# Moving one correction, the addition onto VS, from GpSimd's program to VectorE's

### Which function is being tuned?

```python
e = jnp.stack([tbl_0[ids[:, 0]], ..., tbl_31[ids[:, 31]]], axis=1)      # 512 x 32 x 32
x, res = e, []
for W in (W0, W1):                                                      # 1024 x 128, 4096 x 128
    z = jnp.einsum('bhd,bmd->bhmd', e, x).reshape(b, n * x.shape[1], k)
    x = jnp.einsum('bpd,pj->bjd', z, W)
    res.append(x)
z = jnp.sum(jnp.concatenate(res, axis=1), axis=-1)                      # 512 x 256
h = jnp.concatenate([z, dense_ctx], axis=1)
h = jnp.maximum(h @ W_top1 + b_top1, 0.0)
h = jnp.maximum(h @ W_top2 + b_top2, 0.0)
y = h @ W_top3
```

### Which lines change?

The addition of corrS onto VS leaves GpSimd's program, with its three waits. VectorE does it in tile 0, after the additions onto VX and VO, and waits for `squares_act` first; it has waited for both kinds of correction loads by then. TensorE's wait on `v_squares` stays.

```diff
@@ gpsimd, after the 32 gathers of a tile
-                if t == 1:
-                    pool.wait_ge(squares_act, QTR // WPB)
-                    pool.wait_ge(corrX_loaded[0], 16 * LOADS_HALF)
-                    pool.wait_ge(corrO_loaded, 16 * 4 * LOADS_QUARTER)
-                    nc.gpsimd.tensor_tensor(VS[:, :, :], VS[:, :, :], corrS[:, :, :], ALU.add).then_inc(v_squares, 1)
@@ vector
+            def correct_squares():
+
+                dve.wait_ge(squares_act, QTR // WPB)
+                nc.vector.tensor_tensor(VS[:, :, :], VS[:, :, :], corrS[:, :, :], ALU.add).then_inc(v_squares, 1)
@@ vector, end of tile 0
                     correct_x(1, 1)
                     correct_own(0)
                     correct_own(1)
+                    correct_squares()
```

### What did one profiled run look like?

The page is one execution under the profiler, slowest core; times in us unless marked ns, Lnnn a source line. Parts: engine busy times, 40 slices in busy tenths (PEclk is TensorE's granted clock), DMA queues, the critical chain, the costliest instruction groups (busy, mean ns, idle before and its releaser), DMA issues.

```text
span 285.7 us, 5670 instructions
## 1 busy us (share of the span) xinstructions
PE 220.9 (77%) x2332; PEld 187.4 (66%) x2332; DVE 147.2 (52%) x217; ACT 170.3 (60%) x363; POOL 166.1 (58%) x133
## 2 busy tenths in 40 slices
PE   2999970894857372799949996894999399859996
PEld 2433410884847272798839995783999288749995
DVE  2872403579182326999914039992220789803001
ACT  2366662899943000399997129999630699977002
POOL 4777877788797306898777779887777000000000
PEclk9999995597886857599998999997799989969999
DMA  6999984655422530000000000000000000000000
GB/s 167 279 260 278 281 230 103 150 182 133 124 105 96 153 120 25 9 0 12 12 15 16 14 14 0 7 7 14 12 15 14 2 0 0 0 0 0 0 0 0
DMA packets 29857, 20.33 MB, mean 71 GB/s; under 512 B 4449, under 2 KB 28641, under 8 KB 29362
## 3 DMA queue, kind: packets, MB, share of 16 engines
q1 hardware_dynamic: 25746, 18.03, 22.2%
q0 software_dynamic: 4096, 2.11, 4.4%
HBM read 11.74 MB, written 8.39 MB: 70 GB/s over the span
## 4 chain that ended last, share of the span: by engine, by line
POOL 43%; SPq 16%; issue 12%; PE 12%; DMA 8%; ACT 7%; DVE 2%; POOLq 0%
POOL emb L340 42%; SPq L268 8%; DMA corrS<-cross_scratch_quarter 5%; PE pair L628 3%; PE acc L676 3%; SPq L296 2%; SPq L291 2%; ACT T L385 2%; SPq L280 2%; SPq L243 2%; DMA emb<-tbl_in,idx 2%; POOL VS L348 2%; ACT E L360 1%; PE acc L688 1%; ACT T L387 1%
## 5 line engine op out<-in xcount | busy, mean ns | idle before, releaser
L340 POOL DMA_INDIRECT emb<-tbl_in,idx x128 | 161.5, 1262 | 41.1 <-issue 38.5
L628 PE MATMUL pair<-E,z 128*128 128x128 f32 x512 | 75.8, 309 | 36.9 <-ACT T L388 19.4
L628 PEld LDWEIGHTS pair<-E,z 128*128 128x128 f32 x512 | 69.4, 218 | 41.7 <-issue 24.5
L360 ACT COPY E<-ET 32x256 f32<-32x256 f32 x60 | 40.2, 670 | 45.8 <-DVE ET L495 45.2
L385 ACT COPY T<-sg 64x128 f32<-64x128 f32 x128 | 49.1, 384 | 13.9 <-PE sg L639 8.2
L505 DVE TENSOR_TENSOR z<-ET 128x256 f32<-128x256 f32 x64 | 39.9, 670 | 0.2
L517 DVE COPY T<-pair 64x256 f32<-64x256 f32 x32 | 18.9, 591 | 39.8 <-PE sg L639 28.5
L676 PE MATMUL acc<-T,VX 128*128 128x128 f32 x256 | 33.2, 293 | 6.9 <-DVE VX L482 6.9
L676 PEld LDWEIGHTS acc<-T,VX 128*128 128x128 f32 x256 | 32.1, 208 | 7.7 <-DVE VX L482 7.1
L509 DVE TENSOR_TENSOR z<-ET 128x512 f32<-128x512 f32 x32 | 35.5, 1110 | 0.0
L494 DVE STREAM_TRANSPOSE ET<-emb 128x256 f32<-128x256 f32 x16 | 6.8, 427 | 46.1 <-DMA emb<-tbl_in,idx 46.0
(11 more groups left out here) (87 smaller groups left out, 196.8 us busy)
## 6 DMA issues: line engine op xcount, KB each, us to landing
cross_scratch<-T SPq DMA_DIRECT2D x8, 512.0 KB, 5.7
w<-L_rec_W_in SPq DMA_DIRECT2D x8, 256.0 KB, 5.5
emb<-tbl_in,idx POOLq DMA_INDIRECT x128, 2.7
cross_scratch<-T SPq DMA_DIRECT2D x8, 256.0 KB, 5.5
corrX<-cross_scratch SPq DMA_DIRECT2D x4, 512.0 KB
cross_scratch_quarter<-corrX SPq DMA_DIRECT2D x4, 256.0 KB, 3.5
cross_scratch_quarter<-corrX SPq DMA_DIRECT2D x8, 128.0 KB, 3.3
corrX<-cross_scratch SPq DMA_DIRECT2D x4, 256.0 KB
```

The source lines that it names most:

```text
L340: pool.indirect_dma_start(out=emb[:, t % EMB_RING, f * D:(f + 1) * D], out_offset=None, in_=tables[f][:, :], in_offset=bass.IndirectOffset ...
L360: nc.scalar.copy(view(E, ring * UB * Q * F + q * F, [[Q * F, UB], [QTR, 4], [1, QTR]], (lo, hi)), view(ET, u * UB, [[1, UB], [EXT * BB, 4] ...
L628: last = nc.tensor.matmul(pair_ps[s][c][0:PAIRS, b * Q * F:(b + 1) * Q * F], z[:, ring, bb, s * PAIRS:(s + 1) * PAIRS], E[:, ring, bb, :], ...
```

### What were the times without the change?

| what | value |
|---|---|
| median of 3 runs | 284.95 us (283.25 to 285.43) |
| span of the profiled execution | 285.7 us |
| TensorE busy (PE) | 220.9 us, 77% |
| ScalarE busy (ACT) | 170.3 us, 60% |
| GpSimd busy (POOL) | 166.1 us, 58% |
| VectorE busy (DVE) | 147.2 us, 52% |
| chain that ended last, POOL's gathers | 42% of the span |
| 128 gathers on POOL | 161.5 us, mean 1262 ns |
| the addition onto VS on POOL | 4413 ns, after 14.1 us idle |
| the four additions onto VX on DVE | 9.1 us, mean 2286 ns |

### What was predicted before the run?

GpSimd's idle wait and addition, then TensorE's waits for late gathers, were taken to hold up the kernel. Gains of 1 to 2, 2.59 and 4.90 us, together 8.5 to 9.4, less some 0.5, gave 276.0 us, range 272.5 to 280.0.

### Did it help?

The edit saved 3.1% of the run time.

The kernel with the change took 276.17 us (median of 3 runs, 273.83 to 277.46) against 284.95 us; the ratio is 0.9688 with a 95% interval of 0.9585 to 0.9792. The span of the profiled execution went from 285.7 to 274.7 us.

A forecast was written before the change was run, and what follows sets the result against it.

The forecast's parts named there:

- 1 to 2 us at tile 1: Own-block corrections end 2.0 us sooner, VectorE's squares add about 1.15 us ahead of tile 1's transposes; 1 to 2 us gained.
- 2.59 us at tile 2: TensorE's wait for gathers before tile 2's first pair product goes away, gaining 2.59 us.
- 4.90 us at tile 3: TensorE's wait for gathers before tile 3's first pair product goes away, gaining 4.90 us.
- later correction loads: Correction loads landing later were to give back some 0.5 us of the gain.
- The 18.5 us of earlier start: On GpSimd, tile 2's gathers were to start at about 95.6 instead of 114.1 us.
- lead of 9 to 10 us: Data of tiles 2 and 3 land 9 to 10 us earlier, gathers stalling about 10 us under VectorE's additions.
- 5.4 us of transposes and products: Work in front of the first pair product, 5.4 us, which the earlier landing was said to exceed together with both waits.
- The strongest way to the other side: Gathers' small packets beside the correction loads delay their landing; 12 us of it gives 288 us; chance of slower 0.03.

### Why was the prediction right, and which of its terms were not?

**The main cause.** The change gained 8.8 us because GpSimd no longer stands still, 14.08 us in the kernel before, between the gathers of tile 1 and those of tile 2. The gathers of tiles 2 and 3 land ahead of need, and TensorE's waits for them, 2.59 and 4.90 us in the profile before, are gone. With VectorE still doing the addition but the gathers held until it was done, the kernel took 285.83 us, the time of before (ratio 1.0003, 0.9946 to 1.006). With GpSimd still doing the addition but ten gathers put in front of it, it took 275.22 us (ratio 0.959, 0.9475 to 0.9706). So the order of GpSimd's work made the gain, and the move to VectorE mattered only since it cleared that order.

**The forecast of 276.0 us came out at 276.17, and that it lies so near is in part luck.** It added up 1 to 2 us at tile 1, 2.59 us at tile 2 and 4.90 us at tile 3, and took off 0.5 us; that gives some 276 to 277 us, and it took the lower end. Measured from the start of VectorE's additions onto VO to the end, the profile before has 176.1 us and the profile after 165.8, which is 10.2 us less. (The medians, with 8.8, are the better figure for the whole; the profile is for the parts.) The parts are these:

| part | forecast | in the profiles |
|---|---|---|
| start of tile 1, as far as it reaches the end of its contraction | 1 to 2 us | 0.0 (+62.09 to +62.07) |
| wait in front of tile 2 | 2.59 | 2.75 (first product from +64.68 to +61.91, less the row above) |
| wait in front of tile 3 | 4.90 | 4.9 |
| the rest of tile 2 | none | 1.05 (first product of tile 3 from +118.55 to +109.83, less the rows above) |
| tile 3 to the end | none | 1.5 |
| later correction loads | 0.5 lost | about 0.8 lost, ahead of this count (see below) |

The two waits came out as forecast. The term at tile 1 gave nothing, and 2.6 us that hung on the two waits, and that the forecast did not have, made up for it. The gain itself is known only to within 5.9 and 11.8 us, the interval of the ratio.

**Tile 1 was wrong.** The forecast took the 2.0 us by which the additions onto VO shrink, less about 1 us for VectorE's addition onto VS, as a gain of 1 to 2 us. The additions did shrink (6.64 to 4.62 us), and tile 1's first product did begin 1.8 us earlier. But ScalarE, on whose copies TensorE's pair products wait in nine places (19.5 us in the profile after), began to spread tile 1 only 0.9 us earlier (+8.26 against +9.15), since VectorE's own 1.22 us of adding now stands in front of tile 1's transposes. The remaining lead vanished at the last of tile 1's four units, where TensorE's first 16 pair products took longer than before, behind a wait of over 4 us on ScalarE in both kernels. The kernel before, then the kernel after:

```profile
148.14 2.91 PE L628 MATMUL pair<-E,z 128*128 128x128 f32 x16 [4.13 <-ACT T L388]
```

```profile
146.57 3.78 PE L629 MATMUL pair<-E,z 128*128 128x128 f32 x16 [4.17 <-ACT T L383]
```

The granted clock in those stretches was 0.68 before and 0.50 after.

The lead could have counted. With GpSimd still doing the addition and ten gathers put in front of it, ScalarE began to spread tile 1 at +7.1 (114.11 - 106.98), the same 16 products took 2.87 us at a granted clock of 0.68, and tile 1's contraction ended 2.0 us earlier than in the other two kernels (+60.1 against +62.1). So the addition cost the main path about 2 us on VectorE, in single profiles; the change gained in spite of that. And while gathers are late, a lead at tile 1 is worth nothing: in the kernel with the gathers held until VectorE had added, tile 1 also began 1.7 us earlier, and tile 3 still began 0.5 us later than before (+119.1 against +118.6).

**Tiles 2 and 3 were right, and each gave more than its wait.** Ahead of time, ScalarE also spreads the first two units, and so is free when the first sums are ready: in tile 2 it began copying them out 2.6 us after TensorE's first product (173.39 - 170.79), in the kernel before 3.6 us (177.96 - 174.32). TensorE's wait on those copies, in front of its third group of pair products, shrank from 1.26 to 0.31 us, which is most of the 1.05 us. And TensorE's wait of 4.90 us in front of tile 3 cost more than its length, as the last section shows.

**The 18.5 us of earlier start, and why 9 to 10 arrive.** The forecast was that gathers stall under VectorE's additions for about 10 of the 18.5 us, so that data land 9 to 10 us earlier. The landing of tile 2 was right (9.6 us), the account was not. Tile 2's first gather began 14.4 us earlier, not 18.5, since tile 1's last one ended 4 us later in this execution; 1.6 us of that it lost under an addition onto VX (2.54 us less the 0.94 of a free gather). Three gathers of tile 2, caught under the additions onto VX and VO, lost 3.5 us in all (2.02, 2.28 and 2.02 us, less 0.94 each). The last 1.3 us is what the other gathers of tile 2 lost beyond what tile 2's gathers lost in the kernel before; the longest of them lasted 9.63 us beside VectorE's products, 8.50 us before. For tile 3 the lead was 13.6 us, more than forecast.

The prediction also called this lead of 9 to 10 us more than both waits of TensorE plus the 5.4 us of transposes and products behind a landing. These make 12.9 us, so as a sum that is wrong; but the 5.4 us need not be covered, since they stand behind the landing in both kernels. What the lead has to cover at tile 3 is the two waits, 7.5 us, and what tile 2 gains besides.

That a lead can be eaten up by VectorE's operations was shown by a kernel whose gathers waited for the correction loads alone. Its first gather of tile 2 began 4.0 us earlier than before, counted from the additions onto VO, and its last gather of tile 3 ended within 0.1 us of before; the kernel took 284.03 us (ratio 0.9954, 0.991 to 0.9999), nearly none of the gain.

**Where the gain ends.** With half of the gathers of tiles 2 and 3 left out, the kernel took 275.59 us, against 276.17 us with all of them. So after the change the gathers hold up nothing, and TensorE and ScalarE set the time of tiles 2 and 3.

**The strongest way to the other side did not come about.** Gathers beside the correction loads were to push their landing back, by 12 us for a time of 288 us. From the issue of the last of these loads to the landing that releases the additions onto VO it took 15.5, 15.9 and 15.7 us in the three profiles with gathers of tile 2 beside them, and 15.0, 14.5 and 15.1 us in the three without. That is some 0.8 us on average, near the 0.5 us that the forecast took off; six single profiles do not make it more exact.

### What carries over to other kernels?

Look at an engine that runs its program in order and feeds a later stage: a short operation that waits for something else holds up all that stands behind it, and its cost is above all the idle time in front of it (14.08 us here, against 4.41 us of adding). Move either one, the operation to another engine or later work in front of it, and expect about the waits that the late work causes downstream, with what hangs on them (here 7.5 us and 2.6 us), less what the operation costs in its new place (here about 2 us, which used up the lead at tile 1). An earlier start is worth only what is still left of it when the data land, so follow the first and the last transfer through every stretch in which another engine slows them.

### What did the runs show of the hardware that was not expected?

**A gather waits out VectorE's two-input operations, and gets through where VectorE pauses between two.** The kernel whose gathers waited for the correction loads alone shows it: the additions onto VO take 2.29 us each and end at 108.73 and 111.06 us, and the gathers issued at 107.11 and 109.85 end at 109.55 and 111.87, each 0.8 us behind the end of one addition. The kernel makes VectorE wait for the end of the first addition before the second, and 0.04 us lie between the two (4.62 us less twice 2.29). In the row of products one operation begins before the one ahead of it has ended (in the kernel after, 118.26 against 118.33), and there one gather lasted 9.63 us and ended 0.8 us behind the last product (126.75 against 125.93). A semaphore wait alone is not such a pause: the row has one between its two units, for sums of tile 0 that were long done, and the gather did not get through. That the pause is what lets a gather through is inferred; no run put one in or took one out.

The Trainium skill, page "SBUF — State Buffer", section "Who interferes with whom", says that a VectorE operation with two SBUF inputs contends with GpSimd instructions that read SBUF, which agrees with these gathers and with the 6.64 us that the additions onto VO took beside GpSimd's. The same section tells of a probe in which `tensor_tensor` did not stall DMA, and infers that it takes only the read interface while descriptor generation needs the write interface; the gathers here, indirect ones whose indices lie in SBUF, were stalled (9.63 us instead of 0.94), and the measurement decides. Whether it is the reading of the indices that waits was not tested.

**The same addition took 3.6 times as long on GpSimd, and most of the difference was waiting.** It took 4.41 us against 1.22 us on VectorE (128x1024 float32). VectorE's two additions onto VO beside it, in the kernel before (shortest, median and longest of the two, in ns):

```profile
L488 DVE TENSOR_TENSOR VO<-VO,corrO x2: 2292/3302/4311, 109.6 to 112.0; 128x2048 f32<-128x2048 f32 x2
```

The second one took 4.31 us instead of 2.29. GpSimd's addition began at 109.72, 2.2 us before the end of VectorE's first. With ten gathers put in front of it, it began 1.4 us before the end of VectorE's second one (110.20 against 111.60), took 3.62 us, and VectorE's additions kept their 2.29 us. Less the stretch in which VectorE was already adding, GpSimd's work is 2.2 us both times (4.41 - 2.2 and 3.62 - 1.4), 1.8 times VectorE's 1.22. This is an estimate: it takes the two engines to exclude each other, the one that began later waiting. The Trainium skill, page "GPSIMD Engine Reference", section "Engine selection", gives about 2 times for two inputs, which agrees with the 1.8; no run here has GpSimd's addition by itself.

**A long wait of TensorE cost more than its length.** These are TensorE's first pair products of tile 3 in the kernel before, from its timeline:

```profile
228.19 3.39 PE L628 MATMUL pair<-E,z 128*128 128x128 f32 x16 [4.90 <-DVE z L509]
```

After 4.90 us of standing still they took 3.39 us; behind the contraction without a wait they took 1.95 us in the kernel after. The mean granted clock is 0.58 in 228.2 to 231.6 us of the kernel before, and 1.00 in 218.7 to 220.7 us of the kernel after, so the first stretch ran mostly at 1.2 GHz and the second at 2.4 GHz. That accounts for 1.4 of the 1.5 us which tile 3 gave beside its wait. A wait of 2.59 us, in front of tile 2, left the 16 products at 2.02 us; one of 5.57 us, in the run with the gathers held, made them 3.76 us at a granted clock of 0.50.
